# Values projected in two wide products and turned in blocks; experts chosen in four column groups

**Profile.** How to read it: one execution, slowest core, us unless ns; L and a number is a source line. 1 busy time by engine, 2 the same in 40 slices (tenths; PEclk the granted TensorE clock), 3 DMA queues, 4 the chain that set the end, 5 groups by cost and what they waited for, 6 DMA issues and landing times.

```text
span 114.0 us, 5037 instructions
## 1 busy us (share of the span) xinstructions
PE 100.4 (88%) x2160; PEld 75.7 (66%) x2161; DVE 82.1 (72%) x230; ACT 81.4 (71%) x170; POOL 58.9 (52%) x104
## 2 busy tenths in 40 slices
PE   5647999999698999999999998869796998999990
PEld 2216667796557779468876786555574775889990
DVE  0695779999998994719632999999999997402122
ACT  4192121289788999998998654798986999799420
POOL 4059952494578449122496254802606055599940
PEclk9985599999999999999999999985999999999999
DMA  1689999000000000000000000000000000000122
GB/s 34 195 203 281 412 385 410 2 6 6 0 6 9 6 0 6 0 6 0 0 3 6 0 3 6 0 6 0 6 6 6 0 6 6 3 0 0 52 66 72
DMA packets 4040, 6.29 MB, mean 55 GB/s; under 512 B 898, under 2 KB 3106, under 8 KB 4018
## 3 DMA queue, kind: packets, MB, share of 16 engines
q1 hardware_dynamic: 3776, 5.88, 14.8%
q10 hardware_dynamic: 242, 0.09, 0.6%
HBM read 5.45 MB, written 0.52 MB: 52 GB/s over the span
## 4 chain that ended last, share of the span: by engine, by line
PE 41%; DVE 25%; ACT 19%; issue 10%; DMA 3%; DVEq 0%; ACTq 0%
PE ps L801 10%; PE ps L794 7%; ACT vs L594 6%; DVE peak L1004 4%; PE ps L649 4%; DVE ks L981 3%; PE ps L701 3%; PE ps L662 3%; ACT sc L601 3%; DMA small_sb<-in_smalls 3%; DVE stats_all L913 2%; PE ps L760 2%; DVE pt L1024 2%; PE ps L669 2%; PE ps L826 2%
## 5 line engine op out<-in xcount | busy, mean ns | idle before, releaser
L425 POOL TENSOR_TENSOR rstd<-mv,half_pow 128x2 f32<-128x2 f32 x16 | 11.2, 703 | 22.8 <-DVE mv L916 22.8
L794 PE MATMUL ps<-feat,w_sb 128*128 128x256 f32 x64 | 17.1, 390 | 0.1
L801 PE MATMUL ps<-w_sb,ks 128*128 128x128 f32 x128 | 16.3, 280 | 0.0
L801 PEld LDWEIGHTS ps<-w_sb,ks 128*128 128x128 f32 x128 | 15.4, 192 | 0.8 <-issue 0.2
L622 ACT ACTIVATE ks<-ps,cols_sb 128x256 f32<-128x256 f32 x32 | 12.8, 493 | 2.0 <-PE ps L794 2.0
L794 PEld LDWEIGHTS ps<-feat,w_sb 128*128 128x128 f32 x64 | 11.0, 190 | 2.5 <-issue 1.0
L594 ACT COPY vs<-ps 32x256 f32<-32x256 f32 x32 | 11.5, 360 | 0.6
L981 DVE SCALAR_TENSOR_TENSOR ks<-ps,cols_sb,const_sb 128x1024 f32<-128x1024 f32 x8 | 10.1, 1276 | 0.9 <-PE ps L718 0.8
L1024 DVE STREAM_TRANSPOSE pt<-sc 128x1024 f32<-128x1024 f32 x8 | 9.8, 1222 | 0.5 <-ACT sc L601 0.5
L443 POOL TENSOR_TENSOR mid_b<-mid,rows_sb 128x256 f32<-128x256 f32 x8 | 5.8, 732 | 8.1 <-DVE mid L1037 8.1
L1053 DVE SCALAR_TENSOR_TENSOR post<-ps,small_sb,mid_b 128x128 f32<-128x128 f32 x8 | 2.4, 347 | 10.4 <-PE ps L801 10.4
(11 more groups left out here) (123 smaller groups left out, 234.2 us busy)
## 6 DMA issues: line engine op xcount, KB each, us to landing
bias<-in_fside SPq DMA_DIRECT2D x4, 512.0 KB, 6.7
w_sb<-in_w SPq DMA_DIRECT2D x1, 832.0 KB, 10.1
w_sb<-in_w SPq DMA_DIRECT2D x1, 640.0 KB, 6.5
xin<-in_x SPq DMA_DIRECT2D x4, 128.0 KB, 3.3
out<-post SPq DMA_DIRECT2D x4, 128.0 KB, 1.8
rows_sb<-in_rows SPq DMA_DIRECT2D x1, 448.0 KB, 7.3
w_sb<-in_w SPq DMA_DIRECT2D x1, 192.0 KB, 3.9
wada_sb<-in_w_ada SPq DMA_DIRECT2D x1, 128.0 KB, 2.8
```

The source lines that it names most:

```text
L425: pool.tensor_tensor(rstd[c][:, :], mv[c][:, :, 1], half_pow[:, :], ALU.pow).then_inc(scale_made[c], 1)
L794: pe.matmul(slot(c, i), wf1[layer][:, i * P:(i + 1) * P], feat[c][:, :], start=True, stop=True).then_inc(ffn1_made[c], 1)
L801: last = pe.matmul(slot(c, 0)[:, t * D:(t + 1) * D], act[c][:, i, t * P:(t + 1) * P], wf2[layer][:, i, :], start=(i == 0), stop=(i == FC - 1))
```

**Old kernel.**

| what | us |
|---|---|
| time, median of 2 runs | 116.01 (115.47 to 116.55) |
| the profiled execution's own time | 115.76 |
| its span | 114.0 |
| TensorE (PE) busy | 100.4 |
| VectorE (DVE) busy | 82.1 |
| ScalarE (ACT) busy | 81.4 |
| GpSimd (POOL) busy | 58.9 |
| chain that ended last | PE 41%, DVE 25%, ACT 19%, issue 10%, DMA 3% |

**Reference program.**

```python
# layer 1, 16 heads of 8 features
x = _ln(src) * (1.0 + scale) + shift
q, k, v = (x @ W + b for each of three)            # split in heads
scores = q @ k.T / sqrt(8) + attention_bias, masked
ctx = softmax(scores) @ v
x = x + (ctx @ Wo + bo)
x = x + (_gelu2(h @ W1 + b1) @ W2 + b2)             # h = layernorm of x
# adapter
hidden = gelu(x @ down_W.T + down_b)
Wsel, bsel = expert_W[idx], expert_b[idx]          # idx: one expert for each sequence
hidden = einsum('bsa,boa->bso', hidden, Wsel) + bsel + domain_emb[idx]
x = layernorm(hidden @ up_W.T + up_b + x)
# layer 3: as layer 1, causal, without attention bias; then x + g * (x2 - x)
```

**Modification.** Values: a chunk's projection was 32 products, each with one sequence's features as weights (128x32) and 32 columns of `wv`. It becomes two products with `wv`, or a column-permuted copy `wv_turned`, as weights (128x128), and 128 tokens' features as moving data. The result has features in the partitions. VectorE turns it in 32x32 blocks into a new SBUF tile `vt`, and ScalarE spreads from `vt` in place of PSUM. The copy of the weights adds 64 KB to each layer's load.

Experts: the 32 products of the choice go to four column groups of TensorE in turn, with results in 128 partitions by 256 columns in place of 32 by 1024. ScalarE's one copy becomes four.

The lists gain the `turn_v` steps on VectorE, and some steps trade places. On TensorE the first key projection comes ahead of the first warm-up group, and `bv_out10` ahead of `scores10`.

```diff
@@ -228,13 +229,13 @@
             return small_sb[:, at:at + width]
 
         ident = const("ident")
-        wq, wk, wv, wo, wf1, wf2, wo_turned = ({} for _ in range(7))
+        wq, wk, wv, wv_turned, wo, wf1, wf2, wo_turned = ({} for _ in range(8))
         for layer in (1, 3):
             w = w_sb[layer]
-            wq[layer], wk[layer], wv[layer], wo[layer] = (w[:, i * D:(i + 1) * D] for i in range(4))
-            wf1[layer] = w[:, 4 * D:4 * D + F]
-            wf2[layer] = w[:, 4 * D + F:4 * D + 2 * F].rearrange("p (c n) -> p c n", c=FC)
-            wo_turned[layer] = w[:, 4 * D + 2 * F:]
+            wq[layer], wk[layer], wv[layer], wv_turned[layer], wo[layer] = (w[:, i * D:(i + 1) * D] for i in range(5))
+            wf1[layer] = w[:, 5 * D:5 * D + F]
+            wf2[layer] = w[:, 5 * D + F:5 * D + 2 * F].rearrange("p (c n) -> p c n", c=FC)
+            wo_turned[layer] = w[:, 5 * D + 2 * F:]
...
@@ -355,7 +357,7 @@
 
 
         LAST = CHUNKS - 1
-        experts_ps, ebias_ps = ps[LAST][0:A, 0:A * B], ps[LAST][A:2 * A, 0:B]
+        experts_ps, ebias_ps = ps[LAST][:, 0:A * B // G], ps[LAST][0:A, A * B // G:A * B // G + B]
...
@@ -545,8 +547,10 @@
             def take_experts(layer, c):
 
                 sca.wait_ge(sel_made, 1)
-                sca.copy(wselT[:, :, :].rearrange("a b o -> a o b"),
-                         experts_ps.rearrange("a (o b) -> a o b", b=B)).then_inc(sel_set, 1)
+                for g in range(G):
+                    o0, o1 = g * (A // G), (g + 1) * (A // G)
+                    sca.copy(wselT[:, :, o0:o1].rearrange("a b o -> a o b"),
+                             experts_ps[g * A:(g + 1) * A, :].rearrange("a (o b) -> a o b", b=B)).then_inc(sel_set, 1)
                 sca.copy(ebias[:, :], ebias_ps).then_inc(sel_set, 1)
...
@@ -586,10 +590,10 @@
 
             def spread_v(layer, c):
 
-                sca.wait_ge(projected[c], upto(layer, 5, 5))
+                sca.wait_ge(k_spread[c], upto(layer, 2, 2))
                 sca.wait_ge(mask_scaled[c], 1)
                 for g in range(G):
-                    src = slot(c, 1)[g * 32:(g + 1) * 32, :].rearrange("p (n d) -> p n d", d=DH)
+                    src = vt[c][g * 32:(g + 1) * 32, :].rearrange("p (n d) -> p n d", d=DH)
                     dst = vs[c][g * 32:(g + 1) * 32].rearrange("p b j f -> p (b j) f")
                     sca.copy(dst[:, :, g * DH:(g + 1) * DH], src).then_inc(v_spread[c], 1)
...
@@ -665,9 +669,11 @@
 
                 pe.wait_ge(expert_in, 48)
                 pe.wait_ge(hot_set, 1)
-                for o in range(A):
-                    pe.matmul(experts_ps[:, o * B:(o + 1) * B], expert_sb[:, o * A:(o + 1) * A],
-                              hot[:, 5, :], start=True, stop=True)
+                for at in range(A // G):
+                    for g in range(G):
+                        o = g * (A // G) + at
+                        pe.matmul(experts_ps[g * A:(g + 1) * A, at * B:(at + 1) * B], expert_sb[:, o * A:(o + 1) * A],
+                                  hot[:, 5, :], start=True, stop=True)
...
@@ -695,7 +701,7 @@
                 pe.wait_ge(emb_set, 1)
                 pe.wait_ge(token_map_set, 1)
                 if c == LAST:
-                    pe.wait_ge(sel_set, 2)
+                    pe.wait_ge(sel_set, G + 1)
...
@@ -726,17 +732,14 @@
 
 
                 pe.wait_ge(softmax_steps[c], 1 if layer == 1 else upto(3, 3, SOFTMAX_STEPS[1]))
-                for b in range(HB):
-                    for g in range(G):
-                        at = 32 * group_in(g, b // BANK)
-                        last = pe.matmul(slot(c, 1)[g * 32:(g + 1) * 32, b * 32:(b + 1) * 32],
-                                         feat[c][:, b * S:(b + 1) * S], wv[layer][:, at:at + 32],
-                                         start=True, stop=True)
+                for bank in range(2):
+                    last = pe.matmul(slot(c, 1)[:, bank * P:(bank + 1) * P], (wv, wv_turned)[bank][layer],
+                                     feat[c][:, bank * P:(bank + 1) * P], start=True, stop=True)
                 last.then_inc(projected[c], 1)
 
             def scores(layer, c):
                 pe.wait_ge(small_set, 1)
-                pe.wait_ge(k_spread[c], upto(layer, 1, 1))
+                pe.wait_ge(k_spread[c], upto(layer, 1, 2))
...
@@ -1019,6 +1022,11 @@
                 dve.tensor_tensor(rows_of(sc, c, *bank), score_rows(c, *bank), peaks(c, *bank),
                                   ALU.subtract).then_inc(softmax_steps[c], 1)
 
+            def turn_v(layer, c):
+
+                dve.wait_ge(projected[c], upto(layer, 5, 5))
+                dve.transpose(vt[c][:, :], slot(c, 1)).then_inc(k_spread[c], 1)
...
@@ -1107,7 +1115,8 @@
         heads = a[prefix + "Wo"].reshape(G, J, DH, D).transpose(1, 0, 2, 3)
         swapped, turned = (np.stack([heads[:, group_in(x, bank)] for x in range(G)], axis=1).reshape(D, D)
                            for bank in range(2))
-        parts = [a[prefix + n] for n in ("Wq", "Wk", "Wv")] + [swapped, a[prefix + "W1"]]
+        turned_v = a[prefix + "Wv"].reshape(D, G, 32)[:, [group_in(x, 1) for x in range(G)]].reshape(D, D)
+        parts = [a[prefix + n] for n in ("Wq", "Wk", "Wv")] + [turned_v, swapped, a[prefix + "W1"]]
```

The start of two lists, before and after:

```diff
-        ada10 ada11 transposes_in10 keep_clock_a13 project_k10 project_q10 ada12 scores10 bv_out10
-        keep_clock_b13 transposes_in12 transposes_in11 keep_clock_c13 project_k12 project_k11 project_q11
-        choose_experts00 scores11 project_v10 project_q12 ada13 row_sums10 context10 attn_out10 project_v11
+        ada10 ada11 transposes_in10 ada12 project_k10 project_q10 keep_clock_a13 keep_clock_b13 bv_out10
+        scores10 transposes_in11 transposes_in12 keep_clock_c13 project_k11 project_k12 project_q11
+        choose_experts00 project_q12 project_v10 scores11 ada13 row_sums10 context10 attn_out10 project_v11
...
-        subtract_a10 spread_k11 spread_k12 transpose_probs10 add_bias11 stats_in13 peaks11 subtract_a11
-        normalise10 modulate13 middle10 transpose_probs11 add_bias12 peaks12 subtract_a12 normalise11
+        spread_k12 spread_k11 subtract_a10 turn_v10 stats_in13 add_bias11 transpose_probs10 peaks11
+        subtract_a11 normalise10 modulate13 middle10 turn_v11 transpose_probs11 add_bias12 peaks12
+        subtract_a12 turn_v12 normalise11 spread_k13 middle11 transpose_probs12 add_bias13 peaks13
```

More of the change, by code:

```diff
@@ L49 @@
 FC = F // P
-NQKV = 3 * D
+NQKV = 4 * D
 A, E = 32, 16
@@ L63 @@
     "PE": """
-        ada10 ada11 transposes_in10 keep_clock_a13 project_k10 project_q10 ada12 scores10 bv_out10
-        keep_clock_b13 transposes_in12 transposes_in11 keep_clock_c13 project_k12 project_k11 project_q11
-        choose_experts00 scores11 project_v10 project_q12 ada13 row_sums10 context10 attn_out10 project_v11
[L67 to L70, removed]
+        ada10 ada11 transposes_in10 ada12 project_k10 project_q10 keep_clock_a13 keep_clock_b13 bv_out10
+        scores10 transposes_in11 transposes_in12 keep_clock_c13 project_k11 project_k12 project_q11
+        choose_experts00 project_q12 project_v10 scores11 ada13 row_sums10 context10 attn_out10 project_v11
+        transposes_in13 scores12 project_k13 project_q13 row_sums11 transposes_mid10 project_v12 context11
+        ffn_in_010 ffn_in_110 ffn_in_210 attn_out11 ffn_in_310 scores13 row_sums12 transposes_mid11
+        context12 ffn_out_a10 project_v13 ffn_out_b10 ffn_out_c10 ffn_in_011 attn_out12 adapter_transposes20
+        ffn_in_111 bv_out30 row_sums13 ffn_in_211 adapter_down20 context13 ffn_in_311 adapter_expert20
         transposes_mid12 attn_out13 adapter_up20 ffn_in_012 ffn_in_112 ffn_in_212 ffn_in_312 ffn_out_a11
@@ L75 @@
         scores30 ffn_out_a13 ffn_out_b13 ffn_out_c13 transposes_in31 adapter_transposes23 project_k31
[L76 to L83, removed]
-    "DVE": """
-        rotate_sines10 rotate10 stats_in10 ada_scale00 ada_rows00 stats_in11 small_operands00 modulate10
-        modulate11 stats_in12 spread_k10 one_hot_domains00 modulate12 out_bias10 add_bias10 peaks10
-        subtract_a10 spread_k11 spread_k12 transpose_probs10 add_bias11 stats_in13 peaks11 subtract_a11
-        normalise10 modulate13 middle10 transpose_probs11 add_bias12 peaks12 subtract_a12 normalise11
[L89 to L97, removed]
@@ new lines @@
+        project_q31 project_v30 adapter_down23 scores31 adapter_expert23 transposes_in32 adapter_up23
+        project_v31 project_k32 project_q32 row_sums30 context30 scores32 transposes_in33 row_sums31
+        attn_out30 project_v32 project_k33 project_q33 context31 scores33 transposes_mid30 row_sums32
+        attn_out31 ffn_in_030 ffn_in_130 project_v33 context32 ffn_in_230 ffn_in_330 attn_out32 row_sums33
+        transposes_mid31 context33 ffn_in_031 attn_out33 transposes_mid32 ffn_in_131 ffn_in_231 ffn_in_032
@@ new lines @@
+        ffn_in_132 ffn_in_232 ffn_in_332 ffn_out_a30 ffn_in_331 transposes_mid33 ffn_out_b30 ffn_out_c30
```

(43 more changed lines are left out.)

**Outcome.** Change in run time: +2.8%.

The changed kernel took 118.17 us, median of 11 runs (117.74 to 119.26); the kernel before took 116.13 us, median of 10 (114.28 to 117.25). The ratio is 1.0276, 95% interval 1.021 to 1.0342: slower by about 2.8%. The runs of the changed kernel lie in two clusters, near 117.9 and near 119.1 us, and its trace is of the upper one (118.99 us, span 117.2 us), so a difference of 1 us between two single traces can be that alone.

A forecast was written before the change was run, and what follows sets the result against it. The prediction took VectorE as the first bound where the change acts. It summed 116.0 - 0.3 (wide products) - 0.5 (experts) - 0.4 (warm-up) + 1.4 (turns) = 116.2 us, range 114.2 to 118.0.

The forecast's parts named there:

- The turns: Eight 128x256 turns on VectorE, about 0.35 us each, 2.8 us in all: 1.4 in layer 3, 0.7 in layer 1.
- The gains: Time taken off the chain by wide products (0.3 us), experts (0.5 us) and warm-up (0.4 us), 1.2 us in all.
- VectorE as the bound: VectorE bounds first where the change acts, its digit 9 in nearly every slice at 17-34 us, every one at 62.7-94.
- The new order should hide about a third, 1.4 us left: Reordered steps hide about a third of the turns' cost, leaving 1.4 us of added time in the sum.
- the hand-over: One more hand-over between value projection and spread, listed as added without its own price; it might stall ScalarE.
- the strongest way to slower: Every turn lands on the chain (2.8 us), experts give nothing, the hand-over stalls ScalarE in some stages: 118.6 us.
- wide products: Value projection on TensorE, 0.76 to 0.61 us per stage, 1.2 us over eight stages, 0.3 us counted on the chain.
- experts: Choice of experts at 22 to 26 us: TensorE 1.3 us less, ScalarE's copy 0.5 us less, 0.5 of 1.8 counted.
- warm-up: Warm-up work taken from ahead of the first key projection on TensorE should give about 0.4 us.

**Why the prediction was wrong.**

The forecast was 116.2 us, no change, with a range from 114.2 to 118.0. Measured were 118.17 us, 2.8% slower than before. The main cause of the loss is the block turn of the values on VectorE together with the hand-over to ScalarE: with the turns alone left out, and ScalarE spreading straight from PSUM, the kernel took 116.24 us, ratio 1.0055 (0.9993 to 1.0118) to the kernel before, and with every turn doubled it took 121.76 us. The turns thus cost 1.9 us between medians. Between the traces they cost 2.9 us, of which 1 us can be that the changed kernel's trace is one of its slower executions.

Two terms of the forecast's sum failed, and together they make the miss of 2.0 us. The turns were put at 1.4 us and cost 1.9. The gains were put at 1.2 us and came to nothing: without turns the kernel stood at 116.24 us, and before at 116.13. By medians the gains are the larger part of the miss.

**VectorE as the bound: right.** Between the first bias sum of layer 1 and the key spread of its last chunk it is busy 18.59 of 19.25 us with the turns and 17.36 of 17.40 us without them. In layer 3, between the first and the last key spread, it is busy 23.04 of 23.14 us. A turn delays the next operation by 0.33 to 0.37 us, as the forecast 0.35 us said.

**"The new order should hide about a third, 1.4 us left": this step failed.** It had no row behind it. The whole was wrong in size, and its parts were wrong in place. In layer 3, which was forecast to pay 1.4 us, two turns cost 0.08 us between the first and the last key spread, and the two behind it 0.2 us up to the last GELUs. In layer 1, which was forecast to pay 0.7 us, 2.5 us were lost by 41 us: 1.06 us of turns, 0.63 us in which VectorE waited for a TensorE at low clock, and up to 0.7 us in which ScalarE waited for a turn and spread more slowly. The forecast named the hand-over but gave it no price. The scenario called the strongest way to slower, 118.6 us, had both halves, turns on the chain and a stalled ScalarE, and came nearer than the forecast.

**The gains of 1.2 us (wide products 0.3, experts 0.5, warm-up 0.4): this step failed too.** Between traces the kernel without turns was 0.57 us ahead of the kernel before at the last key spread of layer 1, 0.23 us ahead at the last key spread of layer 3, and 0.30 us behind at the table load ahead of the last GELUs. What costs the 0.5 us behind the last key spread stays open; the order of steps differs there too.

- Experts: the product took 0.72 us, close to the forecast 0.76. The four copies took 2.47 us, not 1.53, since they were priced by another copy of 32x256 that writes in another pattern. With the experts' part alone the kernel took 116.09 us, ratio 0.9899 (0.9798 to 1.0), so the forecast 0.5 us may be there, or nothing.
- Warm-up: the first key product did start at 13.92 us in place of 14.76, but the granted clock from 9 to 14 us was 1.00 in this trace and 0.50 in that of the kernel before, so how much of this is the order is not shown. The first scores start 0.1 us after the first key spread of VectorE ends, as before; VectorE began that spread at 16.23 us in place of 15.40, behind the one-hot steps that its new order puts first. So the scores start at 17.60 us in place of 16.78, and the first bias sum at 19.00 us as at 19.02 before. Nothing of the 0.4 us was left there.
- Wide products: under the new order of steps they are worth 1.3 to 2 us (118.29 us with small products and no turns, 116.24 with wide ones; 115.6 and 114.3 us between the traces' spans), not 0.3. This goes with the new order being bad for the old computation, which under it took 117.48 to 121.40 us.

**Order and clock.** The forecast took the new order of steps as a help of a few tenths. The runs show it as a condition: the new values under the old order took 120.2 us, with or without the new experts. The new order gave back about 2 us of what the values' part costs under the old one, and that is why the loss is 2 and not 4 us. The fall of TensorE's clock was not in the forecast either: from 30 to 34 us the granted clock was 0.55 and 0.60, mostly the lower level of 1.2 GHz, after TensorE had stood idle for 1.82 us waiting for probabilities. Without the turns that idle stretch was 1.49 us and the clock did not fall. Filling the stretch with warm-up products kept the clock at 1.0 and made layer 1 shorter by 0.85 us in the trace, while the kernel took 118.69 us, ratio 1.0149 (1.0054 to 1.0244). What the fall costs in most executions stays open.

**What to carry to other kernels.**

Count an operation moved to an engine that is hardly ever idle as paid in full, unless the trace shows the idle time that takes it. Count that idle time per stretch (here 0.6 us in 23), and price the hand-over to the next engine too, which in layer 1 cost up to 0.7 us beside 1.06 us of turns. A gain whose share on the chain no row shows should count as nothing until a run shows it: here 1.2 us of such gains came to nothing, and that was most of the miss. A hand-tuned order belongs to its computation, so judge a change of both by the four combinations and not by one part alone. Take the price of a copy from one with the same access pattern, not only the same shape.

**What the runs showed of the hardware.**

ScalarE's copy of 32x256 float32 took 0.36 us from PSUM and 0.40 us from SBUF, into the same tile; these are the rows of the changed kernel without its turns and with them:

```profile
L598 ACT COPY vs<-ps 32x256 f32<-32x256 f32 x32 | 11.5, 358 | 0.6
```

```profile
L598 ACT COPY vs<-vt 32x256 f32<-32x256 f32 x32 | 12.8, 399 | 1.2 <-DVE vt L1028 0.5
```

That is 41 ns for each instruction, 1.3 us of ScalarE over 32. The Trainium skill ("VectorE: DVE Perf Modes", on the TRN2 errata) gives ScalarE a fixed part of 224 cycles from SBUF and 172 from PSUM at 1.2 GHz; 52 cycles are 43 ns, an estimate from that page, and the trace agrees.

Four copies of 32x256 into the experts' tile took 0.60 us each, where the same shape from PSUM into `vs`, in another pattern, took 0.36 us. One copy of 32x1024 into the experts' tile had taken 2.00 us, and the four in its place took 2.47 us.

VectorE and GpSimd lengthen each other. The subtraction of the first peaks took VectorE 0.67 us in the kernel before and 1.12 us in the changed one, where a GpSimd sum of two SBUF tiles was under way; GpSimd's own half of the same subtraction took 1.43 us in the kernel before, where it began under VectorE's half, and 1.05 us in the changed one, where VectorE was reading PSUM. The rows of the kernel before:

```profile
21.40 0.67 DVE L1012 TENSOR_TENSOR sc<-sc,peak 128x512 f32<-128x512 f32 x1
21.55 1.43 POOL L472 TENSOR_TENSOR sc<-sc,peak 128x512 f32<-128x512 f32 x1 [1.65 <-DVE peak L1004]
```

The changed kernel's rows:

```profile
21.56 1.05 POOL L474 TENSOR_TENSOR sc<-sc,peak 128x512 f32<-128x512 f32 x1 [2.02 <-DVE peak L1007]
...
23.62 0.73 POOL L445 TENSOR_TENSOR res_b<-res,bo_all 128x256 f32<-128x256 f32 x1
...
23.78 1.12 DVE L1015 TENSOR_TENSOR sc<-sc,peak 128x512 f32<-128x512 f32 x1
```

The Trainium skill ("SBUF — State Buffer", Who interferes with whom) says that a VectorE instruction with two SBUF inputs contends with a GpSimd instruction that reads SBUF, over a shared port pair that it calls an exclusive lock. The trace agrees that the two contend: the GpSimd sum ends at 24.35 us, 0.57 us after the start of the subtraction, and the subtraction lasts 0.45 us longer than the 0.67 us of the kernel before.
